# Another order of the steps on all engines, and other PSUM banks for them, in a fused decoder layer

**Profiler page.** How to read it: one execution, slowest core, us unless ns; L and a number is a source line. 1 busy time by engine, 2 the same in 40 slices (tenths; PEclk the granted TensorE clock), 3 DMA queues, 4 the chain that set the end, 5 groups by cost and what they waited for, 6 DMA issues and landing times.

```text
span 115.0 us, 3378 instructions; the slowest of 8 cores (114.4 to 115.0 us)
## 1 busy us (share of the span) xinstructions
PE 102.6 (89%) x1419; PEld 82.7 (72%) x1419; DVE 90.8 (79%) x182; ACT 69.3 (60%) x127; POOL 37.8 (33%) x64
## 2 busy tenths in 40 slices
PE   6979999999999979999979989999998998999900
PEld 2259997789777869666669855569665997999800
DVE  4497899988968884899979999987385389659781
ACT  4005976996725786837185896875995636546300
POOL 6170646093740099640060000000071035226231
PEclk9999999999999999999999999999999999999998
DMA  2999950000000000891035000000000000000022
GB/s 76 234 226 325 314 188 14 6 0 3 6 0 11 0 6 6 254 250 48 3 61 221 0 3 0 9 0 1 8 0 0 6 0 0 6 0 0 15 79 91
DMA packets 3647, 7.10 MB, mean 62 GB/s; under 512 B 496, under 2 KB 1584, under 8 KB 3632
## 3 DMA queue, kind: packets, MB, share of 16 engines
q1 hardware_dynamic: 3200, 4.53, 13.4%
q0 software_dynamic: 432, 2.36, 7.1%
HBM read 6.29 MB, written 0.52 MB: 59 GB/s over the span
## 4 chain that ended last, share of the span: by engine, by line
PE 55%; DVE 26%; ACT 8%; DMA 4%; issue 3%; POOL 2%; POOLq 1%; SPq 0%; ACTq 0%
PE psum L504 18%; DVE neg_max L950 10%; PE psum L678 9%; PE psum L742 5%; PE psum L601 4%; ACT probs L835 4%; PE psum L756 4%; DMA probs<-halves_dram 4%; PE psum L658 4%; PE psum L513 4%; DVE bn L1010 2%; DVE r L1023 2%; PE psum L622 2%; PE psum L638 2%; PE psum L661 2%
## 5 line engine op out<-in xcount | busy, mean ns | idle before, releaser
L950 DVE TENSOR_REDUCE neg_max<-psum 128x6 f32<-128x768 f32 (+1 forms) x32 | 33.5, 1085 | 1.5 <-PE psum L638 0.8
L835 ACT ACTIVATE probs<-psum 128x768 f32<-128x768 f32 (+1 forms) x32 | 28.2, 918 | 8.4 <-PE psum L661 7.1
L1100 POOL TENSOR_TENSOR rstd_x<-spread_x,half 128x1 f32<-128x1 f32 x8 | 4.9, 613 | 33.3 <-DVE spread_x L1012 33.3
L1111 POOL TENSOR_SCALAR_AFFINE_SELECT probs<-probs 128x512 f32<-128x512 f32 x16 | 10.1, 641 | 8.0 <-ACT probs L835 7.9
L504 PE MATMUL psum<-w_whole,o_turned 64*128 64x256 f32 x64 | 10.0, 396 | 0.1
L678 PE MATMUL psum<-probs,values_cv 128*32 128x256 f32 x128 | 8.4, 384 | 0.1
L846 ACT ACTIVATE x_in<-psum 128x256 f32<-128x256 f32 x12 | 4.5, 384 | 6.3 <-PE psum L742 3.1
L1104 POOL TENSOR_TENSOR stack_ck<-hidden,stack_q 128x256 fp32r<-128x256 f32 x6 | 4.4, 739 | 10.8 <-ACT stack_q L850 10.8
L992 DVE TENSOR_TENSOR hidden<-x_in,psum 128x256 f32<-128x256 f32 x12 | 4.9, 416 | 3.5 <-ACT x_in L846 3.5
L601 PE MATMUL psum<-projected_hi,select 64*128 64x256 f32 x64 | 7.4, 306 | 0.3 <-DVE projected_lo L937 0.2
L622 PE MATMUL psum<-stack_ck,stack_q 64*128 64x256 f32 x64 | 6.9, 305 | 0.6 <-DVE neg_max L950 0.3
(11 more groups left out here) (136 smaller groups left out, 286.5 us busy)
## 6 DMA issues: line engine op xcount, KB each, us to landing
gate_up<-gate_up_dram POOLq DMA_DIRECT2D x2, 768.0 KB, 7.3
down_w<-down_dram POOLq DMA_DIRECT2D x1, 768.0 KB, 5.6
o_un<-x_turned_dram SPq DMA_DIRECT2D x2, 256.0 KB, 4.5
probs<-halves_dram SPq DMA_DIRECT2D x2, 256.0 KB, 4.6
r<-ctx_turned_dram SPq DMA_DIRECT2D x2, 256.0 KB, 8.9
x<-blocks_dram SPq DMA_DIRECT2D x2, 256.0 KB, 9.9
x_in<-x_dram SPq DMA_DIRECT2D x1, 512.0 KB, 10.9
w_whole<-blocks_dram SPq DMA_DIRECT2D x2, 256.0 KB, 11.0
```

The source lines that it names most:

```text
L835: nc.scalar.activation(probs[:, slot:slot + 2, 0:width], two_banks(step)[:, :, 0:width], ACT.Exp, scale=CROSS_SCALE if what[0] == "c" else ...
L950: nc.vector.tensor_reduce(of_both, two_banks(step)[:, :, 0:(512 if what[0] == "c" else 3 * P)] .rearrange("p i (t k) -> p i t k", t=blocks ...
L1111: nc.gpsimd.affine_select(out=on_diagonal, in_=on_diagonal, compare_op=ALU.is_ge, fill=0.0, base=0, pattern=[[0, 4], [1, P]], channel_mult ...
```

**Old kernel.**

| what | value |
| --- | --- |
| median of 3 runs (lowest, highest) | 117.02 us (116.89, 118.57) |
| the profiled execution: time, span | 116.81 us, 115.0 us |
| cores | 114.4 to 115.0 us |
| TensorE matmul | 102.6 us (89%) |
| TensorE weight load | 82.7 us (72%) |
| VectorE | 90.8 us (79%) |
| ScalarE | 69.3 us (60%) |
| GpSimd | 37.8 us (33%) |
| chain that ended last | PE 55%, DVE 26%, ACT 8%, DMA 4%, issue 3% |

**Computes.**

```python
x = _layernorm(x + attn(x, w_qkv, w_o))                       # x (16, 256, 256), 16 heads of 16, causal
x = _layernorm(x + xattn(x, ctx_1024, Wq, bq, Wk, bk, Wv, bv, Wo, bo))
x = _layernorm(x + ffn(x, w_gate, w_up, w_down))              # hidden 768
# attn:  qkv = x @ w_qkv, head by head (q, k, v)
#        softmax(where(causal, q @ k.T / sqrt(256), -1e30)) @ v, then @ w_o
# xattn: q = x @ Wq.T + bq; k, v from ctx_1024 alike; softmax(q @ k.T / 4) @ v, then @ Wo.T + bo
# ffn:   w = w_int / 127; (silu(x @ w_gate.T) * (x @ w_up.T)) @ w_down.T
```

**Patch.** Only the tables differ. They hold the same TensorE steps in another order and in other banks. On the other engines the order is another too, and some steps go to another engine: the rounding of operands (`round`, `roundlo`), some copies out of PSUM (`stack`, `unweigh`), and some low parts of the hidden chunks (`splitlo`). The code of the steps is the same. The tables of TensorE are cut here.

```diff
--- before.py
+++ after.py
@@ -49,68 +49,66 @@
 
 TABLES = {
     "pe": """
-        project.s0.0@01 project2.s0.0 project.s0.1@23 project2.s0.1 stack.sk0.0@45 stack.sq0.0@67 project.s1.0@01
-        stack.sk0.1@23 stack.sq0.1@45 scores.s0.0@67 scores.s0.1@23 project2.s1.0 scores.s0.2@45 scores.s0.3@67
...
-        scores.c0.0@45 weigh.s1.2@6 scores.c0.1@01 scores.c0.2@23 weigh.s1.3 stack.cq0.1@47 turn.s1.0@01
-        normalise.s1.1@56 scores.c0.3@23 output.s1.0@01 turn.s1.1@45 scores.c0.4@67 output.s1.1 maxima.c0.0@23
-        scores.c0.5@45 output.s1.2.3 project.ck1.0@23 exps.c0.0@67 project2.ck1.0 exps.c0.1@45 value.cv.0@01
-        transpose.x1.3@67 transpose.x1.2@45 value2.cv.0 scores.c0.6@67 stack.ck1.0@23 project.cq1.0@45 scores.c0.7@01
-        project2.cq1.0 stack.ck1.1@67 maxima.c0.1@23 stack.cq1.0@01 exps.c0.2@45 exps.c0.3@23 scores.c1.0@01
-        stack.cq1.1@67 scores.c1.1@45 scores.c1.2@23 scores.c1.3@01 exps.c0.4@67 weigh.c0.0@4 exps.c0.5@01
-        scores.c1.4@56 weigh.c0.1 maxima.c1.0@23 exps.c0.6@01 scores.c1.5@56 exps.c0.7@23 weigh.c0.2@7 scores.c1.6@01
-        scores.c1.7@45 exps.c1.0@23 weigh.c0.3 normalise.c0.0@01 exps.c1.1@23 value.cv.1@67 normalise.c0.1@45
-        turn.c0.0@01 maxima.c1.1@23 value2.cv.1 output.c0.0@01 turn.c0.1@45 exps.c1.2@23 output.c0.1 exps.c1.3@67
-        output.c0.2 exps.c1.4@45 output.c0.3 exps.c1.5@23 weigh.c1.0@6 exps.c1.6@01 exps.c1.7@45 weigh.c1.1
-        weigh.c1.2@7 normalise.c1.0@23 weigh.c1.3 transpose.x2.0@01 turn.c1.0@45 transpose.x2.1@23 normalise.c1.1@67
-        output.c1.0@45 chunk.0.0@01 output.c1.1 turn.c1.1@23 chunk.0.1@67 chunk2.0.0 output.c1.2 chunk2.0.1
-        output.c1.3 chunk.0.2@23 chunk.0.3@01 chunk2.0.2.3 chunk.0.4@45 chunk.0.5@67 chunk2.0.4.5 transpose.x2.2@23
-        transpose.x2.3@01 down.0.0@45 down.0.1 chunk.1.0@23 down.0.2 chunk.1.1@01 chunk2.1.0 down.0.3 chunk2.1.1
-        down.0.4 chunk.1.2@67 down.0.5 chunk.1.3@23 chunk2.1.2 chunk.1.4@01 chunk2.1.3 chunk.1.5@45 chunk2.1.4.5
-        down.1.0@67 down.1.1.2.3.4.5
+        project.s0.0@01 project2.s0.0 project.s0.1@23 project2.s0.1 stack.sq0.0@45 project.s1.0@67 stack.sk0.0@01
+        project2.s1.0 stack.sq0.1@23 scores.s0.0@45 stack.sk0.1@01 scores.s0.1@67 scores.s0.2@23 scores.s0.3@45
+        stack.sq1.0@01 scores.s0.4@67 project.s1.1@23 scores.s0.5@01 maxima.s0.0@45 project2.s1.1 stack.sk1.0@67
...
+        output.s1.0@67 turn.s1.1@45 scores.c0.3@23 output.s1.1.2.3 stack.cq0.1@45 project.ck1.0@01 maxima.c0.0@23
+        value.cv.0@67 scores.c0.4@45 project2.ck1.0 transpose.x1.2@23 value2.cv.0 exps.c0.0@45 scores.c0.5@23
+        transpose.x1.3@67 exps.c0.1@45 scores.c0.6@23 project.cq1.0@67 exps.c0.2@45 scores.c0.7@01 project2.cq1.0
+        stack.ck1.0@23 maxima.c0.1@45 stack.cq1.0@01 exps.c0.3@45 stack.ck1.1@23 scores.c1.0@01 scores.c1.1@67
+        stack.cq1.1@45 exps.c0.4@01 scores.c1.2@23 weigh.c0.0@4 scores.c1.3@01 exps.c0.5@56 weigh.c0.1 exps.c0.6@23
+        scores.c1.4@56 exps.c0.7@01 weigh.c0.2@7 maxima.c1.0@23 scores.c1.5@45 normalise.c0.0@01 scores.c1.6@23
+        weigh.c0.3 scores.c1.7@45 exps.c1.0@01 value.cv.1@67 normalise.c0.1@23 turn.c0.0@01 value2.cv.1 maxima.c1.1@45
+        exps.c1.1@23 output.c0.0@01 turn.c0.1@45 exps.c1.2@67 output.c0.1 exps.c1.3@23 output.c0.2 exps.c1.4@45
+        output.c0.3 exps.c1.5@67 weigh.c1.0@2 exps.c1.6@01 exps.c1.7@34 weigh.c1.1 weigh.c1.2@5 normalise.c1.0@67
+        weigh.c1.3 turn.c1.0@01 transpose.x2.0@23 transpose.x2.1@67 normalise.c1.1@45 output.c1.0@01 output.c1.1
+        turn.c1.1@23 chunk.0.0@45 output.c1.2 chunk.0.1@67 output.c1.3 chunk.0.2@23 chunk2.0.0.1 chunk.0.3@01
+        chunk2.0.2 chunk.0.4@45 chunk2.0.3.4 chunk.0.5@67 transpose.x2.2@23 chunk2.0.5 transpose.x2.3@01 down.0.0@45
+        down.0.1 chunk.1.0@23 down.0.2 chunk.1.1@01 chunk2.1.0 chunk.1.2@67 chunk2.1.1 down.0.3 chunk2.1.2
+        chunk.1.3@23 down.0.4 chunk2.1.3 chunk.1.4@67 down.0.5 chunk.1.5@01 chunk2.1.4.5 down.1.0@23 down.1.1.2.3.4.5
 """,
     "act": """
-        round.sq0.0 project.s0.0.1 stack.sk0.1.0 stack.sq0.0 stack.sk0.3 stack.sq0.2.3 round.cv.0 round.ck.0
-        project.s1.0 round.sv.0 project.s1.1 maxima.s0.0 stack.sk1.0.1 stack.sq1.0.1 exps.s0.0.1.2 stack.sk1.2.3
-        stack.sq1.2 maxima.s0.1 exps.s0.3 round.cq.0 value.sv.0 exps.s0.4.5.6.7 maxima.s1.0 project.ck0.0 turn.s0.0.1
-        project.ck0.1 exps.s1.0.1 stack.ck0.1 maxima.s1.1 exps.s1.2.3 value.sv.1 transpose.x1.0.1 exps.s1.4
-        stack.ck0.3 project.cq0.0.1 exps.s1.6.5 stack.cq0.0 exps.s1.7 unweigh.s1.1 stack.cq0.3 turn.s1.0 stack.cq0.2
-        turn.s1.1 maxima.c0.0 exps.c0.0 project.ck1.1 exps.c0.1 transpose.x1.3 project.ck1.0 transpose.x1.2
-        stack.ck1.0.1 project.cq1.0.1 stack.ck1.2 maxima.c0.1 stack.cq1.0 exps.c0.2.3 stack.cq1.3.2 exps.c0.4.5
-        maxima.c1.0 exps.c0.6.7 exps.c1.0 unweigh.c0.1 exps.c1.1 turn.c0.0 maxima.c1.1 exps.c1.2.3.4.5.6.7
-        unweigh.c1.1 transpose.x2.0.1 table.silu.0 turn.c1.1 gate.0.0.1 split.0.0 gate.0.3.2 split.0.1 gate.0.4
-        split.0.2 transpose.x2.2.3 gate.0.5 split.0.4.3.5 gate.1.0 split.1.0 gate.1.1 split.1.1 gate.1.2.3 split.1.2
-        gate.1.4 split.1.3 gate.1.5 split.1.4.5
+        round.x0.0 round.sk0.0 round.sq1.0 project.s0.0.1 stack.sq0.0.1 stack.sk0.0 project.s1.0 stack.sq0.3.2
+        stack.sk0.3.2 stack.sq1.0.1 maxima.s0.0 project.s1.1 stack.sk1.1.0 exps.s0.0 value.sv.0 maxima.s0.1
+        exps.s0.1.2.3.4.5.6.7 stack.sk1.3.2 unweigh.s0.1 maxima.s1.0 turn.s0.0.1 exps.s1.0.1 maxima.s1.1 exps.s1.2.3
+        value.sv.1 transpose.x1.1.0 exps.s1.4 project.ck0.1.0 project.cq0.1.0 exps.s1.5.6 stack.cq0.0 exps.s1.7
+        unweigh.s1.1 turn.s1.0 stack.ck0.2.3 turn.s1.1 stack.cq0.3.2 maxima.c0.0 transpose.x1.2 project.ck1.1
+        exps.c0.0 project.ck1.0 transpose.x1.3 exps.c0.1.2 project.cq1.0.1 stack.ck1.1 maxima.c0.1 stack.cq1.1
+        exps.c0.3 stack.ck1.2.3 stack.cq1.3 exps.c0.4.5 unweigh.c0.0 exps.c0.6.7 maxima.c1.0 unweigh.c0.1 exps.c1.0
+        turn.c0.0 maxima.c1.1 exps.c1.1.2.3.4.5.6.7 unweigh.c1.1 transpose.x2.0.1 table.silu.0 turn.c1.1 gate.0.0.1
+        split.0.0 gate.0.2 split.0.1 gate.0.3.4 split.0.2 transpose.x2.2.3 split.0.4.3 gate.0.5 gate.1.0 split.1.0
+        gate.1.1 split.0.5 gate.1.2.3 split.1.1.3.2 gate.1.4.5 split.1.4.5
 """,
     "dve": """
-        const.clear.0.1 round.x0.0 roundlo.x0.0 round.sk0.0 roundlo.sq0.0 round.sk1.0 round.sq1.0 roundlo.sq1.0
-        roundlo.sk1.0 const.copies.0 project.s0.0 round.x1.0 roundlo.x1.0 project.s0.1 stack.sq0.1 stack.sk0.2
-        scores.s0.0.1.2.3 gather.s0.0 project.s1.0 scores.s0.4 project.s1.1 scores.s0.5.6.7 gather.s0.1 scores.s1.0.1
-        stack.sq1.3 scores.s1.2.3.4.5 roundlo.cv.0 unweigh.s0.0 gather.s1.0 normalise.s0.0 scores.s1.6 unweigh.s0.1
-        roundlo.cq.0 normalise.s0.1 scores.s1.7 project.ck0.1.0 output.s0.0 gather.s1.1 stats.s0.0.1 norm.s0.0.1
-        stack.ck0.0 transpose.x1.0.1 stack.ck0.2 project.cq0.0.1 unweigh.s1.0 stack.cq0.1 normalise.s1.0
-        scores.c0.0.1.2 normalise.s1.1 scores.c0.3.4.5 output.s1.0 stats.s1.1.0 norm.s1.1.0 project.ck1.1
-        transpose.x1.3 project.ck1.0 transpose.x1.2 value.cv.0 scores.c0.6.7 project.cq1.0.1 stack.cq1.1 stack.ck1.3
-        scores.c1.0.1.3.2.4 unweigh.c0.0 scores.c1.5.6.7 normalise.c0.0.1 value.cv.1 turn.c0.1 output.c0.0
-        stats.c0.1.0 norm.c0.1 unweigh.c1.0 norm.c0.0 normalise.c1.0 turn.c1.0 transpose.x2.0.1 normalise.c1.1 up.0.0
-        output.c1.0 up.0.1 stats.c1.0.1 norm.c1.0 up.0.2.3 norm.c1.1 up.0.4 splitlo.0.2 transpose.x2.2.3 up.0.5
-        splitlo.0.5.4 up.1.0.1 down.0.0 stats.y0.1 up.1.2 stats.y0.0 up.1.3 splitlo.1.2 up.1.4 norm.y0.0 up.1.5
-        splitlo.1.4 norm.y0.1 splitlo.1.5 down.1.0 stats.y1.0.1 norm.y1.0.1
+        const.clear.0.1 round.sq0.0 roundlo.sq0.0 roundlo.sk0.0 round.sk1.0 roundlo.sk1.0 roundlo.sq1.0 round.x1.0
+        const.copies.0 project.s0.0 roundlo.x1.0 project.s0.1 stack.sk0.1 project.s1.0 scores.s0.0.1.2.3 gather.s0.0
+        scores.s0.4.5 project.s1.1 scores.s0.6.7 gather.s0.1 scores.s1.0.1.2.3 unweigh.s0.0 roundlo.cv.0 gather.s1.0
+        roundlo.ctx1.0 stack.sq1.2.3 normalise.s0.0 scores.s1.4 normalise.s0.1 scores.s1.5.6.7 output.s0.0 gather.s1.1
+        stats.s0.1.0 norm.s0.1.0 transpose.x1.1.0 project.ck0.1.0 project.cq0.1.0 unweigh.s1.0 stack.cq0.1
+        stack.ck0.0.1 normalise.s1.0 scores.c0.0.1 normalise.s1.1 scores.c0.2.3 output.s1.0 stats.s1.0.1 norm.s1.0
+        scores.c0.4 transpose.x1.2 norm.s1.1 value.cv.0 scores.c0.5 transpose.x1.3 project.ck1.1.0 scores.c0.6.7
+        project.cq1.0 stack.ck1.0 stack.cq1.0 project.cq1.1 scores.c1.0 stack.cq1.2 scores.c1.1.2.3.4.5 normalise.c0.0
+        scores.c1.6.7 normalise.c0.1 value.cv.1 turn.c0.1 output.c0.0 stats.c0.1.0 norm.c0.1 unweigh.c1.0 norm.c0.0
+        normalise.c1.0 turn.c1.0 transpose.x2.0 normalise.c1.1 transpose.x2.1 output.c1.0 stats.c1.1 up.0.0 stats.c1.0
```

(39 more changed lines are left out.)

**Forecast.** The prediction took TensorE to bound the kernel, busy 102.6 of 115.0 us, so only idle time could be won. It summed 0.5 + 0.2 + 0.4 - 0.3 = 0.8 us won, giving 116.2 us, range 114.3 to 118.1.

**After the run.** Change in run time: +0.92%.

The changed kernel took 118.52 us (median of 20 runs, 117.41 to 120.20), the kernel before 117.24 us (median of 20). The ratio is 1.0092, with a 95% interval of 1.0061 to 1.0122; that lies within 2%, clear of 1, and on the slow side. The ratios of this document leave out runs in which a whole die ran at a lower clock and runs more than 1.5% above the fastest of the same kernel.

The account below looks back on a forecast made before the run.

Parts of the forecast that it names:

- the middle: From 50 to 70 us: fewer cross reductions ahead of the second self-attention output cut TensorE's idle time behind VectorE; 0.5 us won.
- the start: First low parts: VectorE does both weight subtractions, GpSimd subtracts x earlier, cutting TensorE's wait; 0.2 us won.
- the end: Last hidden chunks: a 0.89 us normalisation moves behind the last subtraction, so the last matmuls wait less; 0.4 us won.
- new waits: Across the kernel: small waits arise as nearly every bank gets another previous reader; 0.3 us lost.
- The class held to be most likely: Whole kernel: time within 2% of the kernel before, chance 0.77.
- The prediction's own way to a loss: Exponentials and bank hand-overs meet a late reader about four times, 0.8 us each: 120.2 us; slower by over 2%, chance 0.10.

**Why the prediction was wrong.**

The prediction said 116.2 us, within 114.3 to 118.1, from four terms: 0.5 us won in the middle, 0.2 at the start, 0.4 at the end, 0.3 lost to new waits. Measured were 118.52 us against 117.24, a ratio of 1.0092 (1.0061 to 1.0122). The class held to be most likely, within 2%, did come, but with the opposite sign and for a reason that none of the terms has.

**The main cause: GpSimd holds VectorE in the first 12 us.** The change gives GpSimd the subtraction of x0, the filling of two value tiles and the rounding of weights just where VectorE rounds and subtracts what the first projections wait for. The roundings, subtractions and copies that VectorE has there took 1.7 us more than undisturbed, mean of eight cores, where it was 0.3 us before. With only the subtraction of x0 moved back to VectorE the kernel took 117.07 us, ratio 0.9981 (0.9941 to 1.0021) to the kernel before; with GpSimd's fillings and roundings moved out of VectorE's way and x0 left to VectorE, and with TensorE, VectorE and ScalarE in the changed order from the first projection on, the ratio was 1.0018 (0.9989 to 1.0046).

**The start, 0.2 us won: the step that failed.** The prediction saw that VectorE's subtraction took 0.97 us beside one of GpSimd, and read from it that two subtractions on VectorE alone would be quick. It took for granted that the subtraction of x0 would come earlier on GpSimd. It came later: before, VectorE subtracted x0 from 4.4 to 5.1 us; now, on the same core, x0 lands at 4.2 us, is rounded by 4.8 us, and GpSimd subtracts it from 4.9 to 6.2 us, right when VectorE needs to work on the weights. Those two subtractions took 1.74 us instead of 0.76. The low-part matmuls began at 6.86 us (mean of the seven cores at a full clock), 0.44 us later than before. VectorE's first reduction began at 14.17 us on these cores, 0.93 us later than before; 0.24 us of that is work that the new order does ahead of it, so about 0.7 us was lost where 0.2 us was to be won.

**Not one meeting, but a row of them.** Putting back the old first steps alone didn't help (1.0099, and 1.0146 with the self values filled first), and in these traces GpSimd's filling of the cross values at 7 to 10 us and its roundings and subtractions from 10 us on met VectorE's work on the second weights and on x1. Neither did it hurt much to put the new first steps into the kernel before (1.0009, 0.9964 to 1.0055). The order of TensorE matters here: the change puts the third projection, which needs x1's low part, ahead of the first stacked keys, so that a late x1 can hold more. That this is why the same first steps cost less in the old order is argued from the tables, not tested alone. Where data land decides which step is hit, so the cores differ, and the slowest of eight sets the time: in the kernel with the old first steps and the self values filled first, a core without a meeting ended at 114.6 us, another at 116.9 us, both at a clock above 0.99.

**The clock, not in the sum at all.** Where VectorE's first rounding took 1.18 us instead of 0.29, TensorE was idle 1.72 us behind its warm-ups, its granted clock fell to 0.50, that is 1.2 GHz, until 14 us, and the core ended at 118.3 us, 3 us behind the others. A core with a mean clock under 0.9785 was in 10 of 20 runs of the changed kernel and in 17 of 71 of the kernel before (runs above 122 us left out; measured at other times, so that the two shares are no strict comparison). The held rounding is only a part of this: weights that land late can do it too. With the old first steps in the changed kernel one core got its first weights only at 6.5 us, their rounding took the undisturbed 0.29 us, and yet TensorE was idle 1.57 us, the granted clock fell to 0.53 and the core ended at 117.7 us. Two more warm-up matmuls brought the ratio from 1.0092 to 1.0057, and left the mean span of the cores at a full clock nearly as it was (115.30 against 115.40 us). So about a third of the loss is the clock, by an estimate from these two ratios, whose intervals overlap, and the rest is later data, which the other cores show too.

**The middle, 0.5 us won: mis-sized.** The wait for normalised rows fell from 1.6 to 1.1 us. But TensorE's idle time from 50 to 70 us only went from 2.1 to 2.0 us, since other waits took its place: 0.4 us for the cross values, and 0.5 instead of 0.3 us for row maxima of the cross-attention. Outside this stretch TensorE now waits 0.5 us for GpSimd's mask at 31 us. New waits were counted with 0.3 us; that for the mask and that for the cross values alone are 0.9 us.

**The end, 0.4 us won: right in its mechanism, somewhat too large.** The normalisation no longer stands between the last hidden chunks, and the 24 last matmuls run without a stop. From the start of the first to the end of the last they took 3.49 or 3.50 us on every core before and take 3.18 to 3.24 us, so about 0.3 us is won. The 0.89 us of the normalisation were themselves such a meeting: the same step took 0.40 us a moment later, and this one began together with a GpSimd subtraction of 0.74 us.

**What the body gained in all.** From the start of VectorE's first reduction to the end of the work it is 99.65 us before and 99.17 us after, on every core within 0.15 us. Of these 0.48 us, 0.24 are work that now comes ahead of that point (half a projection, 0.71 us, against one stacking, 0.47 us). Some 0.24 us are a true gain, where 0.6 us (0.5 and 0.4 less 0.3) were forecast. This also speaks against the new order of the body as the cause of the loss. From the first reduction to VectorE's last instruction it took 99.2 to 99.4 us on all 16 cores profiled with the old body, and 98.8 to 99.0 us on 63 of the 64 profiled with the changed one, however late the start was. The prediction's own way to a loss, late readers of PSUM banks in the body, is therefore not what happened.

A rule that fits stands in the Trainium skill's page "SBUF — State Buffer", section "SBUF: two separate sides": VectorE and GpSimd share a pair of ports as an exclusive lock, which VectorE wants in its two-port modes or with two SBUF inputs, the latter "only against a GpSimd op that reads SBUF". The traces agree: two roundings of weights beside a filling took 1.39 us instead of 0.50 us, and two subtractions beside a filling their undisturbed 0.76 us, but 1.74 us beside GpSimd's subtraction.

On the clock, the Trainium skill's page "TensorE: Matmul & The Clock Gate", section "Part 1: The HAM clock gate", has a gate that passes half of the pulses for an idle engine and all for a busy one; the granted clock of 0.50 and 1.00 in the windows agrees.

**What to carry to other kernels.**

When a step moves from VectorE to GpSimd, put it on the time line by when its data land, and list what VectorE does beside it. In these traces VectorE's roundings in SBUF were held by GpSimd's fillings and subtractions alike, its copies there by fillings, its subtractions there by GpSimd's subtractions and roundings but not by its fillings. Fillings that need no data are best done before the first data land. In a kernel whose first microseconds feed everything, a gap of TensorE there can cost its length and the clock too, so look at each core's clock and spread, not at the mean of busy time.

**What was not expected of the hardware.**

- A rounding of 256 columns on VectorE took 0.29 us, and 1.18 us when GpSimd had begun a subtraction 0.24 us before; it ended 0.16 us after GpSimd's.
- A landing 0.2 us later made a core end 2.3 us later at a full clock (116.9 against 114.6 us), through several meetings one after the other.
- On one core TensorE was idle 1.72 us behind its 11 warm-up matmuls, and the granted clock fell from 1.00 to 0.50; it stayed there until 14 us, though from 8 us on TensorE was busy at least 1.94 us of every 2.
- A step of VectorE on 8 columns, 0.17 us on another core, took 1.28 us beside a GpSimd subtraction of 512 columns, and TensorE waited 0.75 us for it.
